# First attention of a fused four-layer kernel: value products in fp32 column tiles, scores in row tiles, combining on GpSimd, loops written out

## The diff under test

The values stay in fp32 as stationary 32-column slices (8 columns of a head, a column of ones, zeros), two heads' slices accumulating side by side, and the fp32 exponentials move past them, 256 columns at a time; four score heads write to four 32-row strips of one bank. No low parts are taken. The results are transposed, so `turn_back` brings them back by an fp32 product with the identity, through two more ScalarE copies. Scores use one 32-row tile of the array for each head instead of a key block that is zero elsewhere, so three of the four key copies, the zeroed slots and the stored fill rows are gone. GpSimd splits the maxima and combines; VectorE keeps the reciprocal. All batches of both attentions are written out instead of looped, and the second attention's tokens are read in place instead of from a copy made by DMA.

```diff
-VPARTS = 3
-VCOLS = VPARTS * HEADW_A + 1
+VROWS, VZ = HEADW_A + 1, 32
+OGROUPS = GROUPS
...
-def batches(eng, step, chain=None, links=0):
...
-    with eng.Fori(0, turns) as i:
...
+def batches(step):
+    for b in range(BATCH):
+        step(b, b % SLOTS, b // SLOTS, b == 0, b == BATCH - 1)
+def batch_pairs(step):
+    for b in range(BATCH):
+        step(b, b % 2, b == 0, b == BATCH - 1)
...
-        vp = sb("vp", [P, TILES, HEADS_A, VCOLS], BF16, attn0)
+        vz = sb("vz", [P, TILES, VROWS + HEADS_A * VZ], F32, attn0)
-        kaug = [sb(f"kaug{i}", [P, GROUPS, ROWT, SEQ], BF16, attn0) for i in range(SLOTS)]
-        vbuf = [sb(f"vbuf{i}", [P, TPB, HEADS_A, VCOLS], BF16, attn0) for i in range(SLOTS)]
+        kaug = [sb(f"kaug{i}", [P, GROUPS, SEQ], BF16, attn0) for i in range(SLOTS)]
...
 (SyncE)
-            store_fill(0, qk_first)
-            sp.wait_ge(v_split, 1)
-                sp.dma_start(vbuf[s][:], vp[:, bass.ds(b * TPB, TPB), :, :]).then_inc(aug_loaded[s], 16)
-            for c in range(1, CHUNKS):
-                store_fill(c, qk_rest)
...
-                    sp.dma_start(tok_b[par][:, side, :].rearrange("p (t n) -> p t n", n=P),
-                                 src[:, bass.ds(b * TPB, TPB), :]).then_inc(batch_loaded[par], 16)
...
 (GpSimd)
-            for s in range(SLOTS):
-                nc.gpsimd.memset(qaug[s][:].bitcast(F32), 0.0)
-                nc.gpsimd.memset(kaug[s][:].bitcast(F32), 0.0).then_inc(slot_clear, 1)
...
+            for s in range(2):
+                nc.gpsimd.memset(kaug[s][:], 1.0).then_inc(slot_ones, 1)
+            c.link(nc.gpsimd.memset(vz[:], 0.0))
...
-                    if not lo_on_vector(b, k):
-                        pool.wait_ge(exp_done, b * B_TILES + k + 1)
-                        nc.gpsimd.tensor_tensor(plo[k % PRING][:], pexp[k % PRING][:], hi_of(k), ALU.subtract).then_inc(lo_pool, 1)
+            def split_max(b, half):
+                pool.wait_ge(a_used, b * A_TILES + (half + 1) * (A_TILES // 2))
...
+                c.link(nc.gpsimd.tensor_copy(part[:, :, 0, :], whole))
+                nc.gpsimd.tensor_tensor(part[:, :, 1, :], whole, part[:, :, 0, :], ALU.subtract).then_inc(m_split, 1)
+            def combine(b):
...
+                pool.wait_ge(o_sums, b + 1)
+                c.link(nc.gpsimd.tensor_tensor(rs[:], rs[:], coef[:].unsqueeze(1).broadcast_to([P, TPB * ROWT * 4, 2]), ALU.mult))
+                c.link(nc.gpsimd.tensor_tensor(o, raw[:, :, 0:HEADW_A],
+                                               rs[:].rearrange("p a two -> p (a two)").unsqueeze(2).broadcast_to([P, TPB * ROWT * 8, HEADW_A]),
+                                               ALU.mult))
+                c.link(nc.gpsimd.tensor_tensor(ov[:, :, 0, :], ov[:, :, 0, :], ov[:, :, 1, :], ALU.add))
+                nc.gpsimd.tensor_tensor(xb, xb, ov[:, :, 0, :], ALU.add).then_inc(o_added, 1)
             def step(b, s, turn, first, last):
+                if not last:
+                    split_max(b + 1, 0)
+                if not first:
+                    combine(b - 1)
+                if not last:
+                    split_max(b + 1, 1)
...
 (TensorE: score_a, score_b, times_v, turn_back, order of a step)
+                rows = slice(P // ROWT * r, P // ROWT * r + KROWS)
...
-                                          qaug[s][:, g, P * t:P * t + P], kaug[s][:, g, r, :],
+                                          qaug[s][rows, g, P * t:P * t + P], kaug[s][rows, g, :],
...
+                        row = P // ROWT * (2 * (k % 2) + r)
+                        rows = slice(row, row + KROWS + MROWS)
                         mm = nc.tensor.matmul(ps[:, head_bank(k) + r, SEQ * t:SEQ * t + SEQ],
-                                              kaug[s][:, g, 2 * (k % 2) + r, P * t:P * t + P], qaug[s][:, g, :],
+                                              kaug[s][rows, g, P * t:P * t + P], qaug[s][rows, g, :],
...
-                        for nt in range(TPB):
-                            for lo in range(2):
-                                src = plo[k % PRING][:, r, nt, :] if lo else hi_of(k)[:, r, nt, :]
-                                mm = nc.tensor.matmul(ps[:, BANK_O, at:at + VCOLS], src[:, P * t:P * t + P],
-                                                      v[:, nt, :], start=nt == 0 and lo == 0,
-                                                      stop=nt == TPB - 1 and lo == 1)
+            def times_v(b, g):
+                half, q = g % 2, g // 2
+                pe.wait_ge(exp_done, b * B_TILES + 2 * g + 2)
+                if g % 4 == 0 and b * 2 + g // 4 > 0:
+                    pe.wait_ge(o_saved, b * 2 + g // 4)
+                for nt in range(TPB):
+                    for r in range(ROWT):
+                        at = VZ * (ROWT * r + q) + (0 if half else VROWS)
+                        mm = nc.tensor.matmul(ps[VZ * r:VZ * r + VZ, BANK_O, SEQ * (q % 2):SEQ * (q % 2) + SEQ],
+                                              vz[:, TPB * b + nt, at:at + VZ], pexp[(2 * g + r // 2) % PRING][:, r % 2, nt, :],
+                                              start=half == 0 and nt == 0, stop=half == 1 and nt == TPB - 1)
+                mm.then_inc(pv_done, 1)
+            def turn_back(b, e, last):
+                pe.wait_ge(o_saved, 2 * b + e + 1)
+                bank_m_free(2 * b + (2 if last else 3 + e), 2 * b + e)
+                rows_used = ident[:].rearrange("p (j c) -> p j c", c=VZ)[:, :, 0:2 * VROWS]
+                for q in range(2):
+                    for t in range(TPB):
+                        at = OBACK + (TPB * q + t) * ROWT * 2 * VROWS
+                        mm = nc.tensor.matmul(ps[:, BANK_M, at:at + ROWT * 2 * VROWS].rearrange("p (j c) -> p j c", j=ROWT),
+                                              oTs[e][:, q, P * t:P * t + P], rows_used, start=True, stop=True)
+                mm.then_inc(o_turned, 1)
...
+                    if k == 6 and not first:
+                        turn_back(b - 1, 1, False)
+                    if k == B_TILES - 2:
+                        turn_back(b, 0, last)
                     score_b(b, s, turn, k)
...
-                    if k >= LAG:
-                        times_v(b, s, k - LAG)
+                    if k % 2 and k >= LAG:
+                        times_v(b, (k - LAG) // 2)
...
 (ScalarE)
-            act.wait_ge(qk_rest, 16 * 2 * (PAIRS + CHUNKS - 1))
-            act.wait_ge(v_split, CHUNKS)
+            act.wait_ge(qk_split, 2 * CHUNKS)
...
+                nc.scalar.activation(oTs[e][:], ps[:, BANK_O, :].rearrange("p (q t) -> p q t", q=2), ACT.Copy).then_inc(o_saved, 1)
+            def copy_back(b, e):
...
+                nc.scalar.activation(dst, src, ACT.Copy).then_inc(o_back, 1)
...
 (VectorE)
-                        if k == B_TILES // 2 - 1:
-                            split_max(b + 1, 0)
-                        if k == B_TILES - 1:
-                            split_max(b + 1, 1)
-                    if lo_on_vector(b, k):
-                        dve.wait_ge(exp_done, b * B_TILES + (k + 1))
-                        nc.vector.tensor_tensor(plo[k % PRING][:], pexp[k % PRING][:], hi_of(k), ALU.subtract).then_inc(lo_dve, 1)
-                    if 0 <= k - COMBINE_AT < COMBINE_LINKS and not first:
-                        combine(b - 1, (s - 1) % SLOTS, k - COMBINE_AT)
+                    if k == COMBINE_AT and not first:
+                        sums(b - 1).then_inc(o_sums, 1)
```

More of the change, by code:

```diff
@@ L57 @@
 EHALF = EROWS // 2
[L60 to L69, removed]
 WIDE, HEADS_B, HEADW_B = 1024, 16, 64
@@ L109, in jobs_for_pair @@
         return job_count(b, m - AHEAD_B, last) + 1
-    if isinstance(b, int) and b == 0:
+    if b == 0:
         return JOBS_FIRST.index(("qk", m)) + 1
@@ L137, in link @@
         self.follow()
-def batches(eng, step, chain=None, links=0):
-    step(0, 0, 0, True, False)
-    turns = (BATCH - 2) // SLOTS
-    with eng.Fori(0, turns) as i:
[L146 to L168, removed]
+def batches(step):
[4 more added lines that the diff above has]
+        step(b, b % 2, b == 0, b == BATCH - 1)
 def build(nc, I, out):
@@ L247, in build @@
         rs = sb("rs", [P, TPB * ROWT * 4, 2], F32, attn0)
+        oTs = [sb(f"oTs{i}", [P, 2, SEQ], F32, attn0) for i in range(2)]
+        oraw = [sb(f"oraw{i}", [P, TPB * ROWT, 4, 2, VROWS], F32, attn0) for i in range(2)]
         early, loop_a = ExitStack(), ExitStack()
@@ L478, in load_batch @@
                     row = P // ROWT * r
-                    for side, dst in enumerate((qaug[s][row:row + KROWS + MROWS, :, :],
-                                                kaug[s][row:row + KROWS + MROWS, :, r, :])):
-                        sp.dma_start(dst, qk_dram[side, r, :, bass.ds(b * SEQ, SEQ)].rearrange(
+                    for side, dst in enumerate((qaug[s][row:row + KROWS, :, :], kaug[s][row:row + KROWS, :, :])):
+                        sp.dma_start(dst, qk_dram[side, r, :, SEQ * b:SEQ * b + SEQ].rearrange(
```

(183 more changed lines are left out.)

124 lines of the change are left out of this document (31 added, 93 removed).

## What the kernel has to compute

```python
def L0_xattn(ctx, y):                 # y = layernorm(x)
    q, k, v = y @ Wq.T, ctx @ Wk.T, ctx @ Wv.T
    # q, k: 32 score heads of 4 columns; v: 16 heads of 8 columns
    att = softmax(einsum('bhtd,bhnd->bhtn', q, k) / 2)       # 8 batches, 32 heads, 256 x 256
    att = att[:, :, 0] - lam * att[:, :, 1]                  # pairs of score heads
    return einsum('bhtn,bhnd->bhtd', att, v)
x = x + tanh(g_xattn[0]) * L0_xattn(ctx, layernorm(x))
x = x + tanh(g_ffn[0]) * L0_ffn(layernorm(x))                # 8 experts, capacity 80
x = x + tanh(g_xattn[1]) * L1_xattn(layernorm(x), ctx)       # 16 heads of 64 columns
x = x + tanh(g_ffn[1]) * L1_ffn(layernorm(x))
```

## The kernel as it stood

| What | Value |
|---|---|
| median of 3 runs (lowest to highest) | 821.14 us (820.08 to 821.99) |
| the profiled execution: its own time, its span | 816.62 us, 814.9 us |
| busy over the span: PE, DVE, ACT, POOL | 607.6, 603.0, 339.6, 415.5 us |
| windows 140:180, 180:220, 220:260, 260:300, 300:340: DVE busy | 37.63, 39.16, 38.81, 34.40, 38.80 us |
| the same windows: PE busy | 31.27, 28.89, 29.34, 30.51, 31.51 us |
| the same windows: granted TensorE clock, share of full speed | 0.90, 0.87, 0.83, 0.79, 0.91 |
| 140 to 340 us: `max_a` waiting for TensorE | 10.0 us |
| 140 to 340 us: the links of `combine` on DVE, summed over lines | 34.3 us |
| 140 to 340 us: the maxima's split on DVE (two lines) | 15.4 us |
| 140 to 340 us: `times_v` on PE (two lines) | 96.5 us |
| 140 to 340 us: exponentials on ACT, low parts on POOL | 91.1, 130.1 us |

### One profiled run, no edit

The page is one execution under the profiler, slowest core; times in us unless marked ns, Lnnn a source line. Parts: engine busy times, 40 slices in busy tenths (PEclk is TensorE's granted clock), DMA queues, the critical chain, the costliest instruction groups (busy, mean ns, idle before and its releaser), DMA issues.

```text
span 814.9 us, 20218 instructions
## 1 busy us (share of the span) xinstructions
PE 607.6 (75%) x7998; PEld 479.6 (59%) x7998; DVE 603.0 (74%) x1106; ACT 339.6 (42%) x497; POOL 415.5 (51%) x246
## 2 busy tenths in 40 slices
PE   3636027868775787767357977999989989999875
PEld 1401015645453555546346875898879979889763
DVE  6987019999997999999948776867747666775545
ACT  1500015646453555648220426546444444644421
POOL 8810007766574766768155004856545555655422
PEclk9955559989797888989555998999999989999966
DMA  7332211011010101010240001000000000000001
GB/s 220 86 117 92 104 63 45 19 38 40 17 55 4 56 2 55 19 38 4 74 133 1 1 2 34 9 14 16 2 17 2 15 3 2 2 2 2 3 0 51
DMA packets 35733, 29.74 MB, mean 36 GB/s; under 512 B 4744, under 2 KB 31288, under 8 KB 35512
## 3 DMA queue, kind: packets, MB, share of 16 engines
q1 hardware_dynamic: 35640, 28.39, 11.1%
HBM read 16.58 MB, written 7.86 MB: 30 GB/s over the span
## 4 chain that ended last, share of the span: by engine, by line
PE 45%; DVE 27%; issue 11%; SPq 10%; DMA 3%; ACT 2%; DVEq 0%; ACTq 0%
DVE nmax L1243 10%; PE ps L864 7%; PE ps L884 7%; SPq L469 5%; PE ps L926 4%; DVE plo L1298 3%; DMA qk_dram<-parts 3%; PE ps L870 3%; PE ps L903 2%; PE ps L677 2%; PE ps L904 2%; PE ps L905 2%; DVE mpart L1252 2%; PE ps L906 2%; PE ps L907 2%
## 5 line engine op out<-in xcount | busy, mean ns | idle before, releaser
L589 POOL TENSOR_TENSOR plo<-pexp 128x1024 f16<-128x1024 f32 x92 | 185.2, 2026 | 161.1 <-ACT pexp L1052 160.4
L1243 DVE TENSOR_REDUCE nmax<-ps 128x2 f32<-128x512 f32 x256 | 162.5, 681 | 58.3 <-PE ps L677 56.4
L1052 ACT ACTIVATE pexp<-ps 128x1024 f32<-128x1024 f32 x128 | 130.4, 1024 | 122.6 <-PE ps L704 122.2
L677 PE MATMUL ps<-kaug,qaug 128*128 128x256 bf16 x512 | 112.0, 322 | 77.8 <-DVE nmax L1243 56.2
L623 POOL TENSOR_TENSOR pclo<-pclip 128x1024 f16<-128x1024 f32 x64 | 123.8, 1935 | 72.3 <-DVE pclip L1464 72.3
L677 PEld LDWEIGHTS ps<-kaug,qaug 128*128 128x128 bf16 x512 | 39.9, 105 | 136.4 <-DVE nmax L1243 110.9
L1464 DVE TENSOR_SCALAR pclip<-pclip 128x1024 f32<-128x1024 f32 x64 | 66.1, 1033 | 55.6 <-ACT pclip L1155 55.5
L704 PE MATMUL ps<-qaug,kaug 128*128 128x256 bf16 x512 | 86.9, 298 | 6.3 <-DMA qaug<-mT 3.4
L903 PE MATMUL ps<-v,pclip 128*128 128x65 bf16 x512 | 83.6, 196 | 1.5 <-DVE on L1436 1.5
L904 PE MATMUL ps<-v,pclip 128*128 128x64 bf16 x512 | 83.1, 196 | 0.0
L905 PE MATMUL ps<-v,pclip 128*128 128x64 bf16 x512 | 82.9, 195 | 0.0
(11 more groups left out here) (238 smaller groups left out, 1423.5 us busy)
## 6 DMA issues: line engine op xcount, KB each, us to landing
qk_dram<-parts SPq DMA_DIRECT2D x12, 384.0 KB
qaug<-qk_dram SPq DMA_DIRECT2D x36, 104.0 KB
kaug<-qk_dram SPq DMA_DIRECT2D x36, 104.0 KB
w<-in_L_ffn_w SPq DMA_DIRECT2D x1, 2048.0 KB, 8.6
vbuf<-vp SPq DMA_DIRECT2D x9, 200.0 KB
qk_dram<-parts SPq DMA_DIRECT2D x12, 128.0 KB
x<-in_x SPq DMA_DIRECT2D x4, 256.0 KB, 3.6
wkv<-in_L_xattn_Wkv SPq DMA_DIRECT2D x1, 1024.0 KB, 6.3
```

The lines of the kernel that those rows point to most:

```text
L589: nc.gpsimd.tensor_tensor(plo[k % PRING][:], pexp[k % PRING][:], hi_of(k), ALU.subtract).then_inc(lo_pool, 1)
L677: mm = nc.tensor.matmul(ps[:, BANK_A[a % 2], SEQ * t:SEQ * t + SEQ], qaug[s][:, g, P * t:P * t + P], kaug[s][:, g, r, :], start=True, stop ...
L1052: nc.scalar.activation(pexp[k % PRING][:], ps[:, bank:bank + 2, :].rearrange("p r (n t) -> p r n t", n=TPB), ACT.Exp, scale=SCALE_A).then_ ...
L1243: nc.vector.tensor_reduce(nmax[g // HALF][:, :, r, g % HALF], ps[:, BANK_A[a % 2], :].rearrange("p (t n) -> p t n", t=TPB), AX.X, ALU.max, ...
```

## Expected

VectorE was taken to set the first attention loop's 36.3 us period. Savings of 44 us from seven batches, some 13 from the last, about 12 from loop turns and 3 to 5 from the start gave 745 us, range 682 to 815.

## Measured

Run time went up by 2.3%.

The changed kernel takes 839.46 us (median of 4 runs, 835.59 to 843.53) against 820.95 us before, now also of 4 runs: ratio 1.0228, 95% interval 1.0194 to 1.0263. It is slower by 2.3%, where the forecast was a faster kernel. The profiled execution took 839.39 us, with a span of 837.5 us.

What follows compares the result with a forecast made beforehand.

Steps and rivals of the forecast that it cites:

- the sum: Whole kernel: savings on batches with maxima, last batch, loop turns and start, about 75 us off 821, so 745 us.
- 3.7 us for two steps and 30 us for a batch: First attention's loop, likeliest case: 8 x (2.72 + 1.0) = 30 us a batch, against 36.3 us before.
- the 0.6 us for VectorE to restart after a group: First attention's loop: some 0.6 us to restart, added to whatever a value-product group takes beyond 1.36 us of maxima.
- the stall of 1.0 us in two steps: First attention's loop: VectorE's wait of 1.0 us beside 2.72 us of maxima, with a 1.8 us product group.
- the rival: Value products: four column tiles run at once, 0.9 us a group, about 23.5 us a batch, kernel near 698 us.
- the likeliest case: Value products: each column tile's second pass overlaps the next's first, 1.8 us per group of eight, 30 us a batch.
- 15.4 us a batch: First attention's loop: low parts, combining and splitting maxima leave VectorE, 84.7 / 5.5 = 15.4 us, leaving about 21 us of maxima.
- The 84.7 us: VectorE, 140 to 340 us: low parts 35.0, combining 34.3 and splitting maxima 15.4 us, all to go, over 5.5 batches.
- its four terms: VectorE, 140 to 340 us: maxima 113.5, low parts 35.0, combining 34.3, splitting the maxima 15.4 us.
- The small terms: Outside the batches: about 12 us saved from loop turns and 3 to 5 us from a shorter start.
- The last batch: First attention's last batch: loses its low parts, saving some 13 us.
- The way to the other side: Value products: column tiles don't overlap at all, a batch takes 45 us, kernel near 867 us; chance of slower overall 0.15.

## Review

### Why the prediction was wrong

**Main cause.** TensorE's granted clock stayed at 0.50 (1.2 GHz) through all the batches with maxima, where it had been 0.79 to 0.91, because both kinds of scores, those for the maxima and the transposed ones, now run in narrow row tiles; and the same change made TensorE the engine that the loop waits for. The number that shows it: with the scores put back on all 128 rows, and the fp32 column-tiled value products, the combining on GpSimd and the written-out loops kept, the clock is 1.00, a batch takes 30.4 instead of 42.6 us, and the kernel takes 769.46 us instead of 839.46, although its start is 9.6 us longer (the first transposed scores begin at 116.4 instead of 106.8 us). Instructions that this run leaves as they are got faster by the clock alone: a group of eight value products takes 1.00 instead of 1.86 us, a turn back 1.04 instead of 1.91. With either kind of scores alone back on full rows the clock is 1.00 too (765.60 and 779.18 us). Row tiles put alone into the kernel before lower its clock to 0.50 as well; they cost only 0.4% there, since VectorE was the limit.

**The step that failed** is the sum's silent premise that the new TensorE work would run at the clock of the rows that priced it, which came from the third layer at 0.96 to 1.00. The forecast had 3.7 us for two steps and 30 us for a batch. Two steps took 4.82 us: 1.20, 0.57 and 0.45 us of scores, 1.86 us of value products, 0.69 us of one maximum, 0.05 us between. A batch was eight of these and two turns back (the products that transpose the results) of 1.91 us, about 42.4 us; the trace has 42.6. In the sum's own terms the group of value products was not the trouble: 1.8 us were forecast, 1.86 came. The term that was too small is the 0.6 us for VectorE to restart after a group: the scores next to the group, which have to run before the next maxima, took 1.20 + 0.57 + 0.45 = 2.22 us at the low clock (part of the 1.20 is a wait for another maximum), and 0.39 + 0.54 + 0.23 = 1.16 us on full rows at the full clock. So the stall of 1.0 us in two steps was 4.82 - 4 x 0.69 = 2.06 us.

**Column tiles.** The forecast held two at a time for likeliest, 1.8 us a group, and four at once for the rival, 0.9 us. Four at once is what happens: the sixteen records of a group start four together, 0.43 us apart at the low clock. One after another, eight fp32 products of 256 columns would take an estimated 8 x 0.446 = 3.57 us at the full clock, by the third layer's products of 128 columns (0.223 us each); the group takes 1.00 us there. That 1.86 us came out near the likeliest case's 1.8 is chance: it is four at once at half the clock, not two at once at the full one. The Trainium skill, "TensorE: Matmul & The Clock Gate", section "Why this matters for your kernels", gives 2.38 times for three column tiles; the estimated 3.57 times of four here agrees in kind.

**The price of four at once was too low.** The forecast put a batch near 23.5 us for this case. At clock 1.00 and with full-row scores it took 30.4 us, and 29.7 with the transposed scores still in row tiles. In the chain two maxima (1.30 us), a score pair (0.39), the group (1.00), transposed scores (0.54) and the next score pair (0.23) follow each other and hardly overlap, 3.5 us for two steps; the two turns back, 1.04 us each, were not in the forecast at all. That these 30.4 us stand so near the 30 us of the likeliest case is chance too.

**VectorE's relief was right in kind, a little too large.** 15.4 us a batch were to go, leaving about 21 us of maxima. Its busy time from 140 to 340 us fell from 188.8 to 100.1 us, which is from about 34 us a batch (of 36.3 us) to about 21 us (of 42.6 us), so about 13 us went. The 84.7 us that the forecast added up count the reciprocal (2.7 us), which stays, and stretches where two lines overlap: its four terms make 198.2 us, and VectorE was busy for 188.8. What came free turned into waiting for scores, 99.9 us in place of 10.0.

**The small terms.** The start gained 10.9 us, not 3 to 5: ScalarE no longer waits for the stores to land before it copies the first maxima, so the maxima's rows are issued behind them at once. The chains show it (before, 18.48 us until the stores landed and then the rows; now the rows follow the issue of the stores, 10.02 us to landing); it was not tried alone. The loop turns were to give about 12 us. What the first attention's turn gave (2.85 and 2.24 us of issue there before) can't be told apart from the rest; the third layer as a whole gained 1.2 us. Its two pauses of about 3.5 us at loop turns are gone, but splitting a batch's tokens in place now stands in the chain:

```profile
561.85 2.37 DVE tok_parts L1351 x2
596.23 2.37 DVE tok_parts L1351 x2
```

The second of the two instructions has a median of 2115 ns, where the first batch's took 418 ns. In all seven slow cases GpSimd starts taking a low part (`pclo`) 0.17 to 0.18 us before it and ends about 0.3 us before it does (at 561.93 us for 2.01 us, the subtraction at 562.11 us for 2.12 us); in the first batch GpSimd runs nothing beside it. So the subtraction probably waits for GpSimd, but that was not tried.

The last batch, forecast to gain 13 us, gained an estimated 5: 284.2 - 7 x 36.3 = 30 us before, 323.6 - 7 x 42.6 = 25 us after.

**The range.** The 682 to 815 us would have held the kernel with its scores on full rows (769.46 us). The way to the other side that the forecast named, column tiles that do not overlap at all (867 us; some 853 by its own terms if the last batch's 13 us are kept), is not what happened; a change of the clock was not considered.

### What to carry to other kernels

Packing products into a few rows of the array can cost the clock for everything else on TensorE, as it did here; look at the granted clock of the stretch before reading any duration, and price new TensorE work at both of its levels. When work is taken off the limiting engine, put the whole loop's chain together again on the engine that takes over, with every small product that comes back each batch. Try the parts of a large change apart: here the change without its row tiles is 6.4% faster than the kernel before, and with them 2.3% slower.

### What the runs showed of the hardware that was not expected

A TensorE that the profile shows busy for 40.00 of 40 us can stay at 0.50 of its clock: so it was with 24-row and 26-row score products, 32-column value products and one full product added ahead of each score group for the maxima. The Trainium skill, "TensorE: Matmul & The Clock Gate", Part 1, says that activity releases the throttle and that the clock follows how busy TensorE has been. The trace agrees in the 28 full products ahead of the loop, which raised the clock from 0.50 to 1.00; it does not agree in those 40 us, where the clock stayed at 0.50. With the loop entered at 1.00 after the 28 products, the clock was back at 0.50 by 120 to 122 us, so how the loop was entered is not the cause.

Half of the row tiling left the clock at 1.00, whichever half it was. And in the changed kernel's last batch, which has no scores for the maxima, the clock did not stay low but went up and down. It first rose at 406 us, after some five microseconds of tiled products alone, was back at 0.50 from 410 to 412 us, and rose again:

```profile
400.00:404.00 4.00, 4.00 (x42) 1.31 (x42) 4.00 (x21) 2.63 (x4) 0.00 (x0) 0.50 0.00 1
404.00:408.00 4.00, 2.52 (x32) 0.88 (x28) 0.00 (x0) 3.52 (x5) 0.00 (x0) 0.75 0.02 5
408.00:412.00 4.00, 4.00 (x48) 1.98 (x37) 0.00 (x0) 1.91 (x3) 0.00 (x0) 0.68 0.01 4
412.00:416.00 4.00, 3.48 (x52) 1.32 (x48) 1.58 (x17) 3.82 (x6) 2.36 (x4) 0.90 0.00 0
416.00:420.00 4.00, 2.69 (x37) 1.40 (x29) 0.48 (x2) 3.10 (x4) 0.47 (x1) 0.96 0.02 4
```

What in the mix decides it stays open; the runs settle only that with both halves tiled the loop falls to 0.50 and with either half full it does not.
